# Output projection folded into the value matrix, in a six-layer windowed-attention kernel on eight cores

## What was changed

Once per layer, before the layer's first values, TensorE multiplies each head's value matrix (64 columns) with that head's rows of the output matrix (`join`); ScalarE rounds the product (`round_join`), VectorE makes the rest (`split_join`). A head's values are then 128 wide, in the space of the output, and the weighted sum over all heads accumulates in one bank as the attention's output, which is transposed once (`turn_y`). The probabilities are divided by their sum in SBUF before their transpose. The windows of v are twice as large, in as many transfers. VectorE's rotation of q or k is one instruction in place of three; GpSimd adds the halves in crossed order. Eight transposes fill two banks, which one copy (two for k, one per half of the partitions) empties. Values now use banks 2, 3 and 0, 1, the transposed q banks 0, 1. Both copies of v are ScalarE's. The order of pieces in each engine's list is changed, and one more stage lies between projection and weighing.

```diff
-        vbd = sb("vbd", [P, 2, NW, 2, PAIRS, DH])
+        vwin = sb("vwin", [P, 2, NW, PAIRS, DIM])
...
+        TURN_BANK = {"k": 6, "q": 0, "p": 6}
+        V_BANK, LAST_BANK = (2, 0), (6, 7, 6)
...
-                                sp.dma_start(vbd[r:r + WIN, v, w, h, :, :].rearrange("p m d -> p (m d)"), src).then_inc(v_moved, 16)
+                                sp.dma_start(vwin[r:r + WIN, v, w, :, :].rearrange("p m c -> p (m c)"), src).then_inc(v_moved, 16)
...
-                def turn_o(T, j):
-                    pe.wait_ge(on_ready, T + 1)
-                    turn("o", T, j, on[:, :])
+                def turn_p(T):
+                    pe.wait_ge(p_ready, T + 1)
+                    turn("p", T, prob[:, :], (copied["p"], T + 1))
+
+                def turn_y(T):
+                    pe.wait_ge(copied["y"], T + 1)
+                    nc.tensor.transpose(ps[:, Y_BANK, P:2 * P], ysb[:, :], ident[:, :]).then_inc(turned["y"], 1)
+
+                def join(l, g):
+                    pe.wait_ge(raw_in[V_PIECE % 2], 16 * ((PIECES * l + V_PIECE) // 2 + 1))
+                    pe.wait_ge(wo_in, 16 * (l + 1))
+                    take_pair(pe, join_bank(l), (v_split, 2 * l + g + 1))
+                    for m in range(4 * g, 4 * g + 4):
+                        for h in range(2):
+                            head = slice(h * DH, (h + 1) * DH)
+                            mm = nc.tensor.matmul(ps[:, join_bank(l) + h, (m % 4) * P:(m % 4 + 1) * P],
+                                                  raw[head, V_PIECE % 2, m * DIM:(m + 1) * DIM], wo[head, m, :], start=True, stop=True)
+                    mm.then_inc(joined, 1)
...
                 def values(T, h):
-                    bank = take_ring(pe, "v", T, h)
-                    product(bank, T, wv_hi[:, h * 512:(h + 1) * 512], wv_lo[:, h * 512:(h + 1) * 512]).then_inc(turned["v"], 1)
+                    take_pair(pe, V_BANK[h], (v_copied[h], T + 1))
+                    for j in range(2):
+                        mm = product(V_BANK[h] + j, T, wvo_hi[:, h, j * 512:(j + 1) * 512], wvo_lo[:, h, j * 512:(j + 1) * 512])
+                    mm.then_inc(turned["v"], 1)
...
                 def weigh(T):
-                    for bank in (4, 5):
-                        take(pe, bank, (on_ready, T + 1))
+                    take(pe, Y_BANK, (y_done, T + 1))
                     for m in range(PAIRS):
                         for w in range(NW):
-                            mm = nc.tensor.matmul(ps[w * WIN:(w + 1) * WIN, 4 + m // 4, (m % 4) * P:(m % 4 + 1) * P],
-                                                  pT[:, m, w * WIN:(w + 1) * WIN], vbd[:, T % 2, w, :, m, :], start=True, stop=True)
+                            mm = nc.tensor.matmul(ps[w * WIN:(w + 1) * WIN, Y_BANK, 0:DIM], pT[:, m, w * WIN:(w + 1) * WIN],
+                                                  vwin[:, T % 2, w, m, :], start=(m == 0), stop=(m == PAIRS - 1))
                     mm.then_inc(pv_done, 1)
-
-                def outputs(T):
-                    ...
-                    for m in range(PAIRS):
-                        mm = nc.tensor.matmul(ps[:, 1, 0:P], wo[:, m, :], oT[:, m, :], start=(m == 0), stop=(m == PAIRS - 1))
-                    mm.then_inc(wo_done, 1)
...
+                def copy_y(T):
+                    act.wait_ge(pv_done, T + 1)
+                    nc.scalar.copy(ysb[:, :], ps[:, Y_BANK, 0:DIM]).then_inc(copied["y"], 1)
...
+                def round_join(l, g):
+                    act.wait_ge(joined, 2 * l + g + 1)
+                    nc.scalar.copy(wvo_hi[:, :, g * 512:(g + 1) * 512], ps[:, join_bank(l):join_bank(l) + 2, :]).then_inc(vhi_ready, 1)
...
+                def rotate(T, g, done):
+                    src = by_head(banks(2 * g, 2)).rearrange("p (o h) d -> p o h d", o=1).broadcast_to([P, 2, HEADS, DH])
+                    o = T % TILES * (4 * DH) + 2 * g * DH
+                    table = rot[T // TILES % 2][:, o:o + 2 * DH].rearrange("p (c o d) -> p c o d", c=2, o=1).broadcast_to([P, 2, HEADS, DH])
+                    nc.vector.tensor_tensor(turn2[:, g, :, :].rearrange("p c (h d) -> p c h d", d=DH), src, table, ALU.mult).then_inc(done, 1)
...
-                def copy_v(T, h):
-                    nc.vector.tensor_copy(vsb[:, T % 2, h * 512:(h + 1) * 512], ps[:, ring_bank["v", T, h], :]).then_inc(v_copied[h], 1)
+                def split_join(l, g):
+                    nc.vector.tensor_tensor(wvo_lo[:, :, part], ps[:, join_bank(l):join_bank(l) + 2, :], wvo_hi[:, :, part],
+                                            ALU.subtract).then_inc(v_split, 1)
...
                 def share(T):
-                    dve.wait_ge(pv_done, T + 1)
-                    nc.vector.tensor_tensor(by_head(on[:, :]), by_head(banks(4, 2)), per_head(rden[:, T % 2, :]), ALU.mult).then_inc(on_ready, 1)
+                    nc.vector.tensor_tensor(by_head(prob[:, :]), by_head(prob[:, :]), per_head(rden[:, T % 2, :]), ALU.mult).then_inc(p_ready, 1)
```

More of the change, by code:

```diff
@@ L94, in build @@
         w1_lo = [sb(f"w1_lo{i}", [P, 2 * FF], F32R) for i in range(2)]
-        w2 = sb("w2", [P, 3, DIM])
+        w2 = [sb(f"w2{i}", [P, 3, DIM]) for i in range(2)]
         vec = [sb(f"vec{i}", [P, 9]) for i in range(2)]
@@ L160, in build @@
         raw_in = [sem(f"raw_in{i}") for i in range(2)]
-        rot_in, wo_in, ff_in = sem("rot_in"), sem("wo_in"), sem("ff_in")
-        vbd_clear = sem("vbd_clear")
+        rot_in, wo_in = sem("rot_in"), sem("wo_in")
+        ff_in = [sem(f"ff_in{i}") for i in range(2)]
+        vsb_clear = sem("vsb_clear")
         whi_ready, w_split, rot_ready = sem("whi_ready"), sem("w_split"), sem("rot_ready")
@@ L169, in build @@
         k_ready, q_ready = sem("k_ready"), sem("q_ready")
-        turned = {n: sem(f"{n}_turned") for n in "qkpov"}
-        copied = {n: sem(f"{n}_copied") for n in "qkpo"}
+        turned = {n: sem(f"{n}_turned") for n in "qkpyv"}
+        copied = {n: sem(f"{n}_copied") for n in "qkpy"}
+        joined, vhi_ready, v_split = sem("joined"), sem("vhi_ready"), sem("v_split")
         top_ready = [sem(f"top_ready{i}") for i in range(2)]
@@ L268, in at_chunk, with at_weights @@
                 piece(f, *which)
-        def at_weights(s, piece, k):
+        def at_weights(s, piece, k, *which):
             l = layer_beside(s, k)
             if l is not None:
-                piece(l, k)
+                piece(l, *(which or (k,)))
         bank_read = {}
@@ L284, in take, with take_pair @@
             bank_read[bank] = read
[L286 to L295, removed]
-        def load_piece(sp, l, k):
[L298 to L301, removed]
+        def take_pair(pe, bank, *read):
+            take(pe, bank, *read)
+            take(pe, bank + 1, *read)
+        def load_piece(sp, l, k):
+            if k == Q_PIECE:
+                after(sp, joined, 2 * l)
+            else:
+                after(sp, w_split, SPLITS * l + {K_PIECE: 0, W1_PIECE: 1, V_PIECE: 2}[k])
+            c = {Q_PIECE: 0, K_PIECE: INNER}.get(k)
+            source = rows("w1", l) if k == W1_PIECE else rows("wvt", l) if k == V_PIECE else rows("wqk", l)[:, c:c + INNER]
             sp.dma_start(raw_piece(l, k), source).then_inc(raw_in[k % 2], 16)
@@ L305, in load_rot @@
             after(sp, rot_ready, l)
-            after(sp, k_parts, 3 * (l - 1) * TILES)
-            after(sp, q_parts, 3 * (l - 1) * TILES)
+            after(sp, k_parts, (l - 1) * TILES)
+            after(sp, q_parts, (l - 1) * TILES)
             sp.dma_start(rot[l % 2][:, :], t["rot"]).then_inc(rot_in, 16)
@@ L311, in load_wo @@
         def load_wo(eng, l):
-            after(eng, wo_done, l * TILES)
+            after(eng, joined, 2 * l)
             eng.dma_start(wo[:, :, :].rearrange("p a c -> p (a c)"), rows("wo", l)).then_inc(wo_in, 16)
         def load_ff(eng, l):
[L316 to L319, removed]
+            after(eng, x_done, NCH * (l - 1))
+            eng.dma_start(w2[l % 2][:, 0:2, :], rows("w2", l)[0:2 * P, :].rearrange("(j p) c -> p j c", p=P)).then_inc(ff_in[l % 2], 16)
+            eng.dma_start(w2[l % 2][0:FF - 2 * P, 2, :], rows("w2", l)[2 * P:FF, :]).then_inc(ff_in[l % 2], 16)
+            eng.dma_start(vec[l % 2][:, :], rows("vec", l)).then_inc(ff_in[l % 2], 16)
         def round_up(act, l, k):
             act.wait_ge(raw_in[k % 2], 16 * ((PIECES * l + k) // 2 + 1))
-            if k == V_PIECE:
-                after(act, turned["v"], 2 * l * TILES)
-            elif k == W1_PIECE:
+            if k == W1_PIECE:
                 after(act, up_done, 3 * NCH * (l - 1))
@@ L335, in split @@
             hi, lo = parts(l, k)
[L336 to L338 removed]
+            pool.wait_ge(whi_ready, SPLITS * l + k + 1)
             nc.gpsimd.tensor_tensor(lo, raw_piece(l, k), hi, ALU.subtract).then_inc(w_split, 1)
@@ L414, in _ @@
                     l, i = divmod(s, TILES)
+                    if s == 1:
+                        sp.wait_ge(s1_pv, TILES)
+                        sp.wait_ge(s1_xn, TILES)
```

(156 more changed lines are left out.)

299 lines of the change are left out of this document (97 added, 202 removed).

## The program it belongs to

```python
def attn_layer(x, Wqkv, qs, ksc, Wo):
    qkv = x @ Wqkv                       # 128 -> 3 * 1024
    q, k, v = jnp.split(qkv, 3, -1)      # 16 heads of 64
    ...
    q = l2norm(q) * qs
    k = l2norm(k) * ksc
    ...
    q = q * cos * scale + rotate_half(q) * sin * scale
    k = k * cos * inv + rotate_half(k) * sin * inv
    out = local_attention(q, k, v)       # softmax over 64 keys, times v
    out = out.transpose(0, 2, 1, 3).reshape(b, n, INNER)
    return out @ Wo                      # 1024 -> 128
for i in range(DEPTH):                   # 6 layers
    x = attn_layer(shift_tokens(x), Wqkv[i], q_scale[i], k_scale[i], Wo[i]) + x
    x = ffn_layer(shift_tokens(x), ln_g[i], ln_b[i], W1[i], b1[i], W2[i], b2[i]) + x
```

## Baseline

| | before |
|---|---|
| time, median of 3 runs | 620.28 us (620.09 to 621.45) |
| span of the profiled execution, slowest core | 621.1 us |
| cores' spans | 611.0 to 621.1 us |
| TensorE matmul busy | 567.8 us, 91% |
| VectorE busy | 504.0 us, 81% |
| ScalarE busy | 421.9 us, 68% |
| GpSimd busy | 458.6 us, 74% |
| transfers, bytes moved | 55.10 MB, mean 89 GB/s |

### One profiled run, no edit

The page is one execution under the profiler, slowest core; times in us unless marked ns, Lnnn a source line. Parts: engine busy times, 40 slices in busy tenths (PEclk is TensorE's granted clock), DMA queues, the critical chain, the costliest instruction groups (busy, mean ns, idle before and its releaser), DMA issues. The chain is left out here.

```text
span 621.1 us, 17660 instructions; the slowest of 8 cores (611.0 to 621.1 us)
## 1 busy us (share of the span) xinstructions
PE 567.8 (91%) x6675; PEld 471.0 (76%) x6675; DVE 504.0 (81%) x854; ACT 421.9 (68%) x732; POOL 458.6 (74%) x216
## 2 busy tenths in 40 slices
PE   4965899988999998999999999999999999999874
PEld 2654688867788876888878788878888788888663
DVE  0768998879898878898889898898898888988443
ACT  3614666856768766777868778768788857678441
POOL 7438998884787884888787987886888877766301
PEclk9987999998999997999999999999999999999995
DMA  8422333343333343233243333243443222222200
GB/s 227 102 85 53 101 99 95 81 115 81 83 96 100 80 116 95 78 87 106 76 118 103 105 92 98 81 116 91 114 103 82 48 69 81 67 64 66 70 1 22
DMA packets 34591, 55.10 MB, mean 89 GB/s; under 512 B 9806, under 2 KB 14156, under 8 KB 34508
## 3 DMA queue, kind: packets, MB, share of 16 engines
q1 hardware_dynamic: 31258, 50.45, 31.4%
q10 hardware_dynamic: 3250, 3.52, 1.9%
HBM read 22.14 MB, written 0.33 MB: 36 GB/s over the span
## 5 line engine op out<-in xcount | busy, mean ns | idle before, releaser
L469 POOL TENSOR_TENSOR rn<-ss,half 128x16 f32<-128x16 f32 x30 | 87.2, 2908 | 38.7 <-DVE ss L1114 38.4
L478 POOL TENSOR_TENSOR t<-t 128x1024 f32<-128x1024 f32 x30 | 72.6, 2420 | 33.1 <-DVE t L1077 32.4
L474 POOL TENSOR_TENSOR rn<-ss,half 128x16 f32<-128x16 f32 x30 | 88.6, 2952 | 3.3 <-DVE ss L1118 3.3
L482 POOL TENSOR_TENSOR t<-t 128x1024 f32<-128x1024 f32 x30 | 71.4, 2381 | 21.6 <-DVE t L1077 21.6
L1073 DVE TENSOR_TENSOR t<-ps,rot 128x1024 f32<-128x1024 f32 x60 | 73.3, 1222 | 15.2 <-ACT sq L866 10.8
L1077 DVE TENSOR_TENSOR t<-ps,rot 128x512 f32<-128x512 f32 x120 | 76.7, 680 | 0.0
L889 ACT COPY kpad<-ps 64x512 f32<-64x512 f32 x120 | 69.5, 580 | 3.7 <-PE ps L598 1.5
L598 PE MATMUL ps<-ident,t 128*128 128x128 f32 x480 | 68.7, 284 | 2.7 <-POOL t L487 0.9
L598 PEld LDWEIGHTS ps<-ident,t 128*128 128x128 f32 x480 | 55.5, 145 | 17.0 <-issue 6.8
L619 PE MATMUL ps<-wqk_lo,xs_hi 128*128 128x512 f32 x120 | 56.3, 469 | 7.6 <-DVE xs_lo L1054 7.6
L684 PEld LDWEIGHTS ps<-vbd,pT 128*32 128x32 f32 x1920 | 51.2, 111 | 12.1 <-issue 12.0
(11 more groups left out here) (133 smaller groups left out, 1395.0 us busy)
## 6 DMA issues: line engine op xcount, KB each, us to landing
vbd<-vsb SPq DMA_DIRECT2D x480, 64.0 KB, 2.0
raw<-in_wqkv SPq DMA_DIRECT2D x18, 512.0 KB, 4.0
rot<-in_rot SPq DMA_DIRECT2D x6, 640.0 KB, 5.1
wo<-in_wo ACTq DMA_DIRECT2D x5, 512.0 KB, 3.6
raw<-in_w SPq DMA_DIRECT2D x6, 341.0 KB, 3.4
qk_sc<-in_qk_sc SPq DMA_DIRECT2D x6, 128.0 KB, 6.5
w<-in_w ACTq DMA_DIRECT2D x5, 128.0 KB
t<-in_xT SPq DMA_DIRECT2D x1, 512.0 KB, 4.1
```

Source lines behind the costliest of these rows:

```text
L469: nc.gpsimd.tensor_tensor(rn[:, T % 2, 1, :], ss[:, T % 2, 1, :], half[:, :], ALU.pow).then_inc(k_norm, 1)
L474: nc.gpsimd.tensor_tensor(rn[:, T % 2, 0, :], ss[:, T % 2, 0, :], half[:, :], ALU.pow).then_inc(q_norm, 1)
L478: nc.gpsimd.tensor_tensor(t1[:, 1, :], t1[:, 1, :], t2[:, 1, :], ALU.add).then_inc(k_added, 1)
L482: nc.gpsimd.tensor_tensor(t1[:, 0, :], t1[:, 0, :], t2[:, 0, :], ALU.add).then_inc(q_added, 1)
```

## Forecast, written ahead of the run

TensorE was taken as the bound: 0.54 us less work per tile saves 16 us over 30 tiles, waits return 6 us, giving 610 us, 8 times in 10 between 597 and 628.

## Timing with the edit

New time over old: 1.1705, so slower.

The changed kernel takes 726.88 us (median of 725.9, 726.1, 727.6 and 746.6), the kernel before 620.69 us beside it: 1.1705 times as long, 95% interval 1.1659 to 1.1752. In the run of 746.6 us the cores of one die showed a lower granted clock than the others; the ratio leaves it out. The prediction was 610 us.

The account below looks back on a forecast made before the run.

Parts of the forecast that it names:

- TensorE bounds the kernel: Wherever the change acts, TensorE was taken as the bound: busy 97.18 of 99.00 us in a steady stretch.
- TensorE's work falls by 0.54 us per tile: Per tile, 2.75 us removed against 1.38, 0.12 and 0.71 us added on TensorE; 16 us less over 30 tiles.
- The other engines hold about their load: VectorE, ScalarE and GpSimd: instructions dropped, added or widened were to leave their load about the same.
- Waits give back 0.2 us of TensorE per tile: TensorE waits around the single transpose and shared banks 0 to 3: 0.2 us per tile, 6 us, of the saving lost.
- the start and the end: First stage and end of the kernel: claimed to change by a few us at most.
- The doubled moves of v should hold: Twice the bytes of v in the same 16 transfers, against a DMA share of 0.36, were to cost nothing.
- The strongest way to the other side: Shared banks or doubled moves of v leave TensorE idle 1 us more per tile: 634 us; slower overall had chance 0.25.

Follow-up runs that it names:

- the fold alone: Kernel before plus only the folding of the output matrix (join, double-width values, probabilities divided before their transpose, one output transpose), old order of lists: 723.13 us, 1.1659 times.

## Afterwards

### Why the prediction was wrong

**TensorE bounds the kernel.** True before: it was busy 196.2 of 200 us in the middle of the layers. After the change it is busy 170.2 of 200, and the chain between the engines sets the step.

**TensorE's work falls by 0.54 us per tile (2.75 us of transposes and output product removed, 1.38 us of wider values, 0.12 us of one transpose and 0.71 us of join added).** Right, and on the low side. The join took 2.2 us per layer, 0.44 per tile, not 0.71, so the sum is 0.81. In a run of the changed kernel in which GpSimd's long instructions were replaced by powers, where the clock was 0.99, TensorE was busy 184.0 of 200 us at a layer of 94.0 us (the mean of 94.8 and 93.3), that is 86.5 us per layer; before it was 98.1% of 92.1 us, 90.4 us. The difference, 3.9 us per layer, is 0.78 per tile.

**The other engines hold about their load.** This step failed. The prediction counted their instructions at the durations of before. Five groups of VectorE's small instructions (the rests of x, the floor of the sums, the shifted copy, the diagonal of the layer norm) went from 27.6 to 86.8 us at the same sizes, because they now fall beside GpSimd's scaling, additions and splits: 1.68 and 1.60 us for two subtractions that took 0.28 and 0.29, each ending 0.15 us after GpSimd's instruction did. In the kernel before, these subtractions stood beside GpSimd's powers of 16 columns, and none of 60 took more than 0.29 us. That alignment of two lists was worth more than the work the change saves, and no busy time of the profile shows it.

**Waits give back 0.2 us of TensorE per tile.** The term that was mis-sized. TensorE's idle time per layer went from 1.7 us (1.9% of 92.1) to 16.3 us (14.9% of 109.2): 2.9 us more per tile. And where it had waited 2.6 us for the rest of x the clock was granted at 0.63 over the next 4.6 us, most of them at 1.2 GHz instead of 2.4, with matmuls 0.42 us apart instead of 0.23; the middle of the run had 0.94. So busy time per layer rose from 90.4 to 92.9 us though the work fell. Together that is 17.1 us per layer in the middle of the run. Over the whole run, the way from the first tile's attention result to the last tile's grew by 87 us (520.7 to 607.5), and the first came 16 us later (97.7 us, not 81.6): the join of the first layer and the added stage stand ahead of it, and the second tile's projection of k begins at 61.8 us, not 52.4. The prediction had put the start and the end at a few us.

**The doubled moves of v should hold.** Right: with the transfers cut to half size the changed kernel took 728.7 us, against 726.9.

**The strongest way to the other side, 1 us more idle per tile through shared banks or moves, 634 us.** Idle time it was, but 2.9 us per tile, with the clock falling on top, and by another cause.

The main cause is VectorE and GpSimd blocking each other on SBUF. With GpSimd's additions, scaling and later splits replaced by powers of equal length that touch few bytes of SBUF (GpSimd kept quiet), the changed kernel took 655.8 us instead of 726.9: 71 of 106 us. The kernel before, with only its two powers per tile replaced by additions of equal length, went from 621 to 786 us. The order of the lists is not the only culprit: the fold alone, with the order of work of the kernel before, took 723 us, and 669 us with a quiet GpSimd. There it was the division of the probabilities, which had read PSUM and now reads SBUF alone (1.22 us before, 3.39 us beside an addition); some 25 us of that loss, in both, came at the start, where VectorE waited 24 and 21 us for tables that were fetched late. Moving that division ahead of the rotations made it 758 us.

The Trainium skill, page "SBUF — State Buffer", section "Who interferes with whom", says that VectorE and GpSimd share one pair of ports as an exclusive lock, taken by a VectorE instruction with two SBUF inputs against one of GpSimd that reads SBUF, and by a copy, cast or `tensor_scalar` in a two-port mode; whoever comes second waits to the end. The trace agrees for GpSimd's scalings and splits (subtractions of 1.68 and 1.60 us instead of 0.28 and 0.29) and for its additions (the division, 3.39 us instead of 1.22), but not for its powers, which read SBUF too: beside a power of 10 columns a subtraction took 0.28 us. The measurement decides here: it was not the number of GpSimd's busy microseconds that counted but which of its instructions they were.

What stays open: the 35 us left with a quiet GpSimd. In the traces 14 us of them are the later start (first attention result at 95.9 us, not 81.6) and 17 us fall between the first tile's result and the last's (537.7 us, not 520.7). There TensorE stood idle 7.5 us per layer instead of 1.7, which its 3.9 us less work do not make up; these waits ended most often with the diagonal, ScalarE's wide copies of v and the copy of the weighted sum. Whether one-bank copies or unshared banks would return it was not tried, nor were the new lists with the old arithmetic.

### What to carry to other kernels

Before moving a VectorE instruction, or changing an input of one from PSUM to SBUF, look at what GpSimd does beside it: a small instruction can cost the whole remaining length of GpSimd's, 1.68 us where it had taken 0.28. The duration of one instruction against the same shape in another trace (0.29 and 0.85 us in the mean for the rests of x) is the sign to look for, as busy shares hide it. A tuned order of work may owe its speed to such an alignment, and a change that saves work but shifts the phase must be priced by it. And an experiment that moves a change onto another list must take along the list of the transfers: a table fetched 35 us later held VectorE for 24 us at the start of the fold with the old order of work.

### What the runs showed of the hardware

The block goes both ways, and it chains. In the changed kernel, VectorE, GpSimd and TensorE around 425 us:

```profile
424.29 1.23 DVE L1139 TENSOR_TENSOR prob<-prob,rden 128x1024 f32<-128x1024 f32 x1
425.97 2.42 DVE L1162 TENSOR_TENSOR sqc<-ident,rstd 128x128 f32<-128x128 f32 x1 [0.45 <-POOL rstd L498]
```

```profile
424.36 1.57 POOL L498 TENSOR_TENSOR rstd<-var,half 128x1 f32<-128x1 f32 x1 [1.35 <-DVE var L1156]
425.91 2.33 POOL L339 TENSOR_TENSOR wqk_lo<-raw,wqk_hi 128x1024 fp32r<-128x1024 f32 x1
```

```profile
428.45 0.78 PE L724 MATMUL ps<-sqc,ones 128*128 128x128 f32 x2 [2.94 <-DVE sqc L1162]
```

A power of one column takes 1.57 us, as the division stands beside it for its first 1.2 us (four of the five powers of one column in the first stage of the kernel before took 0.54 to 0.55 us, the fifth, beside VectorE's scaling of the tables, 1.79); the diagonal that needs it then starts just after a split and takes 2.42 us instead of 0.30; TensorE waits 2.94 us. So a power was held up here, while those of 10 and 16 columns held up none of the subtractions beside them (0.28 and 0.29 us). And the loss feeds itself: behind TensorE's waits of 2.6 and of 2.9 us the clock was granted at 0.63 over the next 4.6 us, so that slower matmuls followed. Not every wait did this: behind the 1.9 us for the division, in the fold with the old order of work, the clock stayed at 1.00 over the next 4.6 us.
